# Graph layer with f32 products split in three passes: one PSUM bank per sum, the cross products first, and a pipelined LayerNorm

## What was changed

- `large` is one bank and is drained before the next block's first product; `lead` has six banks, and ScalarE fills it with one instruction of 1536 elements per unit, ahead of `a1_sb`, in place of two (1024 and 512). VectorE makes `d_sb` with one instruction in place of two.
- Per unit TensorE's order is plain, cross, leading, trailing; it was plain, leading, cross, trailing. The two plain products that were drawn ahead at a block's start are in their units again, and the last unit of all, which went as plain f32 with its load in two halves, goes like every other.
- At a block's end VectorE drains `large` right behind the last cross products, and `small` behind the last trailing ones.
- `base` is made by GpSimd with two instructions (units 10 and 12) in place of one on VectorE (unit 12).
- LayerNorm's loops are written out. The statistics of group g+1 stand between the dependent steps of group g; transposed rows have three places in PSUM in place of two and are made two groups ahead; the first unit of `adj` is loaded in two halves.

The diff, cut; new semaphores, indices and the removed TensorE, ScalarE and LayerNorm code are left out where the listing above has them.

```diff
...
-        large = ctx.enter_context(nc.psum_tensor("large", [P, 2, BM], F32))
+        rstd = sb("rstd", [P, 2, TILES_G])
+        large = ctx.enter_context(nc.psum_tensor("large", [P, BM], F32))
         small = ctx.enter_context(nc.psum_tensor("small", [P, BM], F32))
-        lead = ctx.enter_context(nc.psum_tensor("lead", [P, 5, BM], F32R))
+        lead = ctx.enter_context(nc.psum_tensor("lead", [P, SLOTS * N_SPLIT, BM], F32R))
...
-            return lead[:, bass.ds(g % 2 * 2 + k // BT, 1), k % BT * F:(k % BT + 1) * F].bitcast(F32)
+            return lead[:, g % ROWS * 2 + k // BT, k % BT * F:(k % BT + 1) * F].bitcast(F32)
...
             half = TILES_G // 2
             sp.dma_start(x_sb[:, 0:half, :], x_t[0, :, 0:half * P]).then_inc(begin_loaded, 16)
             sp.dma_start(x_sb[:, half:TILES_G, :], x_t[0, :, half * P:TILES_G * P]).then_inc(x_loaded[0], 16)
-            for u in range(UNITS):
+            half = TILES_U // 2
+            sp.dma_start(adj_sb[:, 0, 0:half, :], adj_t[0, 0, :, 0:half, :]).then_inc(begin_adj, 16)
+            load_x(1)
+            sp.dma_start(adj_sb[:, 0, half:TILES_U, :], adj_t[0, 0, :, half:TILES_U, :]).then_inc(adj_loaded[0], 16)
+            load_x(2)
+            for u in range(1, UNITS):
                 if u >= RING:
                     sp.wait_ge(unit_used, u - RING + 1)
                 load_unit(0, u)
-                for g in x_ahead.get(u, []):
-                    load_x(g)
+                if u + 2 < GROUPS:
+                    load_x(u + 2)
...
                 s = u % SLOTS
+                if u == 10:
+                    pool.wait_ge(base_loaded, i * 32 + 32)
                 pool.wait_ge(a1_ready, split_units(i, u) + 1)
                 if not (isinstance(i, int) and i == 0 and u < FIRST + SLOTS):
                     pool.wait_ge(unit_used, i * UNITS + (u - SLOTS + 1))
                 nc.gpsimd.tensor_tensor(a2_sb[:, s, 1:N_SPLIT, :], adj_sb[:, u % RING, 1:N_SPLIT, :],
                                         a1_sb[:, s, 1:N_SPLIT, :].bitcast(F32), ALU.subtract).then_inc(a2_pool, 1)
 
+            def base(i, u):
+
+                if u == 10:
+                    nc.gpsimd.tensor_scalar(base_sb[:, :], base_sb[:, :], ALPHA, 1.0,
+                                            ALU.mult, ALU.mult).then_inc(base_scaled, 1)
+                if u == 12:
+                    pool.wait_ge(base_scaled, i + 1)
+                    nc.gpsimd.tensor_tensor(base_sb[:, :], base_sb[:, :], xrow_sb[:, :],
+                                            ALU.add).then_inc(base_summed, 1)
+
             for u in range(FIRST, UNITS):
                 trailing_parts(0, u)
-            with pool.Fori(1, BLOCKS - 1) as i:
+                base(0, u)
+            with pool.Fori(1, BLOCKS) as i:
                 for u in range(UNITS):
                     trailing_parts(i, u)
-            for u in range(UNITS - 1):
-                trailing_parts(BLOCKS - 1, u)
+                    base(i, u)
...
+            def early_products(u, k0=0, k1=TILES_U):
+
+                for k in range(k0, k1):
+                    pe.wait_ge(h_ready, u * TILES_U + k + 1)
+                    if k < N_SPLIT:
+                        tile = early_h[:, u * N_SPLIT % (EARLY * SPLIT_G) + k, :]
+                    else:
+                        tile = plain_h[:, u, :]
+                    mm = nc.tensor.matmul(large[:, :], tile, adj_sb[:, u % RING, k, :],
+                                          start=(u == 0 and k == 0), stop=False)
+                if k1 == TILES_U:
+                    mm.then_inc(unit_used, 1)
+
+            def plain_product(i, u):
+
+                pe.wait_ge(adj_loaded[u % RING], i * (16 * LAPS) + 16 * (u // RING + 1))
+                nc.tensor.matmul(large[:, :], plain_h[:, u, :], adj_sb[:, u % RING, N_SPLIT, :],
+                                 start=(u == 0), stop=False)
+
+            def cross_products(i, u):
+
+                pe.wait_ge(d_ready, split_units(i, u) + 1)
+                for k in range(N_SPLIT):
+                    mm = nc.tensor.matmul(large[:, :], e_sb[:, u * N_SPLIT + k, :], d_sb[:, u % SLOTS, k, :],
+                                          start=False, stop=(u == UNITS - 1 and k == N_SPLIT - 1))
+                mm.then_inc(d_used, 1)
 
             def leading_products(i, u, first):
 
...
+                                          start=False, stop=(u == UNITS - 1 and k == N_SPLIT - 1))
+                mm.then_inc(unit_used, 1)
 
             pe.wait_ge(identity_ready, 1)
             turn(0)
-            for u in range(UNITS):
-                if u < FIRST:
-                    pe.wait_ge(adj_loaded[u % RING], 16 * (u // RING + 1))
-                    for k in range(TILES_U):
-                        pe.wait_ge(h_ready, u * TILES_U + k + 1)
-                        mm = nc.tensor.matmul(large[:, 0, :], stationary(u, k), adj_sb[:, u % RING, k, :],
-                                              start=(u == 0 and k == 0), stop=False)
-                    mm.then_inc(unit_used, 1)
-                    if u + 1 < GROUPS:
-                        turn(u + 1)
-                else:
-                    if u % len(SPLIT) == 0:
-                        pe.wait_ge(h_split, u // len(SPLIT) + 1)
-                    unit_plain(0, 0, u)
-                    unit_split(0, 0, u, u == FIRST, u == UNITS - 1)
-            with pe.Fori(0, BLOCKS // 2 - 1) as pair:
-                for odd in (1, 0):
-                    i = block_of(pair, odd)
-                    begin_block(i, odd)
-                    for u in range(2, UNITS):
-                        unit_plain(i, odd, u)
-                        unit_split(i, odd, u, False, u == UNITS - 1)
-                    pe.wait_ge(out_ready, i)
-
-            i, u = BLOCKS - 1, UNITS - 1
-            begin_block(i, 1)
-            for j in range(2, UNITS - 2):
-                unit_plain(i, 1, j)
-                unit_split(i, 1, j, False, False)
-            unit_plain(i, 1, u - 1)
-            pe.wait_ge(adj_loaded[u % RING], i * (16 * LAPS) + 16 * (u // RING + 1))
-            plain_products(1, u, 0, TILES_U // 2)
-            leading_products(i, u - 1, False)
-            trailing_products(i, u - 1, True).then_inc(end_small_ready, 1)
-            pe.wait_ge(end_loaded, 16)
-            plain_products(1, u, TILES_U // 2).then_inc(unit_used, 1)
-            cross_products(i, 1, u - 1, True).then_inc(unit_used, 1)
+            pe.wait_ge(begin_adj, 16)
+            early_products(0, 0, TILES_U // 2)
+            turn(1)
+            pe.wait_ge(adj_loaded[0], 16)
+            early_products(0, TILES_U // 2)
+            turn(2)
+            for u in range(1, FIRST):
+                pe.wait_ge(adj_loaded[u % RING], 16 * (u // RING + 1))
+                early_products(u)
+                if u + 2 < GROUPS:
+                    turn(u + 2)
+            for u in range(FIRST, UNITS):
+                if u % len(SPLIT) == 0 or u == FIRST:
+                    pe.wait_ge(h_split, u // len(SPLIT) + 1)
+                plain_product(0, u)
+                cross_products(0, u)
+                leading_products(0, u, u == FIRST)
+                trailing_products(0, u)
+            with pe.Fori(1, BLOCKS) as i:
+                for u in range(UNITS):
...
             def leading_part(i, u):
 
                 s, count = u % SLOTS, split_units(i, u) + 1
-                begun = not (isinstance(i, int) and i == 0)
+                reused = not (isinstance(i, int) and i == 0 and u < FIRST + SLOTS)
                 act.wait_ge(adj_loaded[u % RING], i * (16 * LAPS) + 16 * (u // RING + 1))
-                if begun or u >= FIRST + SLOTS:
+                if reused:
+                    act.wait_ge(a2_dve, count - SLOTS)
+                nc.scalar.activation(lead[:, s * N_SPLIT:(s + 1) * N_SPLIT, :], adj_sb[:, u % RING, 0:N_SPLIT, :],
+                                     ACT.Copy, scale=BELOW).then_inc(lead_ready, 1)
+                if reused:
                     act.wait_ge(a1_used, count - SLOTS)
                     act.wait_ge(a2_pool, count - SLOTS)
                 nc.scalar.activation(a1_sb[:, s, :, :], adj_sb[:, u % RING, 0:N_SPLIT, :],
                                      ACT.Copy, scale=BELOW).then_inc(a1_ready, 1)
-                if begun or u >= FIRST + SLOTS:
-                    act.wait_ge(a2_dve, count - SLOTS)
-                nc.scalar.activation(lead[:, s * 2:s * 2 + 2, :], adj_sb[:, u % RING, 0:2, :],
-                                     ACT.Copy, scale=BELOW).then_inc(lead01_ready, 1)
-                if begun or u >= FIRST + 1:
-                    act.wait_ge(d_ready, count - 1)
-                nc.scalar.activation(lead[:, 4:5, :], adj_sb[:, u % RING, 2:3, :],
-                                     ACT.Copy, scale=BELOW).then_inc(lead2_ready, 1)
...
+            def statistics(g, k):
+
+                if k % BT == 0:
+                    dve.wait_ge(rows_ready, g * (TILES_G // BT) + (k // BT + 1))
```

(181 more changed lines are left out.)

112 lines of the change are left out of this document (37 added, 75 removed).

## The computation

```python
def reference(x, adj, h0):           # x, h0: (8192, 128) f32; adj: (8192, 8192) f32
    h = jnp.maximum(layernorm(x, axis=-1, eps=1e-5), 0.0)    # no gain, no bias
    return x + 0.9 * (adj @ h) + 0.1 * h0
```

## Baseline

| | before |
|---|---|
| median of 3 runs | 823.57 us |
| the profiled execution, by the run's clock | 821.19 us |
| span of its trace | 819.1 us |
| TensorE busy (matmul) | 780.2 us, 95% |
| ScalarE busy | 741.1 us, 90% |
| VectorE busy | 690.0 us, 84% |
| GpSimd busy | 596.2 us, 73% |
| DMA queue, share of 16 engines | 90.6%, 348 GB/s |
| granted TensorE clock, mean | 0.998 |

### Its profile

The page is one execution under the profiler, slowest core; times in us unless marked ns, Lnnn a source line. Parts: engine busy times, 40 slices in busy tenths (PEclk is TensorE's granted clock), DMA queues, the critical chain, the costliest instruction groups (busy, mean ns, idle before and its releaser), DMA issues.

```text
span 819.1 us, 10994 instructions
## 1 busy us (share of the span) xinstructions
PE 780.2 (95%) x2847; PEld 526.8 (64%) x2847; DVE 690.0 (84%) x962; ACT 741.1 (90%) x817; POOL 596.2 (73%) x259
## 2 busy tenths in 40 slices
PE   6879999999999999999999999999999999999997
PEld 3436666766666666666766667666666666666674
DVE  4878888888888888888888888889888888888886
ACT  3679899989999899999989999898999989999894
POOL 0128787878788787787878788787778878778783
PEclk9999999999999999999999999999999999999999
DMA  9997898999999899998989999899998989989880
GB/s 358 420 375 263 310 392 328 388 344 358 358 350 396 320 382 354 345 396 326 389 318 379 359 342 398 330 383 339 358 385 327 393 320 380 354 346 400 325 332 14
DMA packets 45229, 285.39 MB, mean 348 GB/s; under 512 B 5024, under 2 KB 5024, under 8 KB 12576
## 3 DMA queue, kind: packets, MB, share of 16 engines
q1 hardware_dynamic: 45216, 285.23, 90.6%
HBM read 281.02 MB, written 4.19 MB: 348 GB/s over the span
## 4 chain that ended last, share of the span: by engine, by line
PE 71%; DVE 12%; ACT 6%; issue 5%; POOL 2%; DVEq 1%; DMA 1%; POOLq 0%; ACTq 0%; SPq 0%
PE large L270 20%; PE large L263 17%; PE small L246 16%; PE small L255 16%; DVE d_sb L486 4%; DVE a_sb L489 3%; ACT lead L385 3%; ACT a_sb L381 3%; POOL a_sb L211 2%; DVE d_sb L492 2%; DVE stats L410 1%; DMA adj_sb<-adj_t 1%; PE large L300 1%; DVEq L410 0%; DVE base_sb L461 0%
## 5 line engine op out<-in xcount | busy, mean ns | idle before, releaser
L211 POOL TENSOR_TENSOR a_sb<-adj_sb,a_sb 128x1024 fp32r<-128x1024 f32 x245 | 588.9, 2404 | 158.7 <-ACT a_sb L381 158.6
L486 DVE SCALAR_TENSOR_TENSOR d_sb<-lead,adj_sb 128x1024 fp32r<-128x1024 f32 x245 | 299.2, 1221 | 104.0 <-ACT lead L385 104.0
L381 ACT ACTIVATE a_sb<-adj_sb 128x1536 fp32r<-128x1536 f32 x245 | 363.4, 1483 | 17.4 <-issue 13.9
L246 PE MATMUL small<-a_sb,h_sb 128*128 128x512 f32 x735 | 299.8, 516 | 3.3 <-DVE base_sb L470 1.7
L270 PE MATMUL large<-adj_sb,plain_h 128*128 128x512 f32 x492 | 249.3, 593 | 0.0
L385 ACT ACTIVATE lead<-adj_sb 128x1024 fp32r<-128x1024 f32 x245 | 246.3, 1005 | 0.0
L263 PE MATMUL large<-d_sb,e_sb 128*128 128x512 f32 x735 | 212.7, 398 | 21.3 <-POOL a_sb L211 10.5
L246 PEld LDWEIGHTS small<-a_sb,h_sb 128*128 128x128 f32 x735 | 137.3, 188 | 129.3 <-issue 80.7
L255 PE MATMUL small<-a_sb,h_sb 128*128 128x512 f32 x735 | 209.3, 393 | 0.0
L263 PEld LDWEIGHTS large<-d_sb,e_sb 128*128 128x128 f32 x735 | 134.6, 188 | 65.8 <-DVE d_sb L492 36.4
L492 DVE SCALAR_TENSOR_TENSOR d_sb<-lead,adj_sb 128x512 fp32r<-128x512 f32 x245 | 167.2, 683 | 0.0
(11 more groups left out here) (30 smaller groups left out, 105.6 us busy)
## 6 DMA issues: line engine op xcount, KB each, us to landing
adj_sb<-adj_t SPq DMA_DIRECT2D x255, 1024.0 KB, 5.6
base_sb<-h_t SPq DMA_DIRECT2D x16, 256.0 KB, 5.6
xrow_sb<-x_t SPq DMA_DIRECT2D x16, 256.0 KB, 5.7
out_t<-out_sb SPq DMA_DIRECT2D x16, 256.0 KB, 5.5
x_sb<-x_t SPq DMA_DIRECT2D x7, 512.0 KB, 9.6
adj_sb<-adj_t SPq DMA_DIRECT2D x2, 512.0 KB, 5.8
x_sb<-x_t SPq DMA_DIRECT2D x2, 256.0 KB, 3.0
```

The costliest lines, as they stand in the source:

```text
L211: nc.gpsimd.tensor_tensor(a2_sb[:, s, 1:N_SPLIT, :], adj_sb[:, u % RING, 1:N_SPLIT, :], a1_sb[:, s, 1:N_SPLIT, :].bitcast(F32), ALU.subtra ...
L246: mm = nc.tensor.matmul(small[:, :], h1_sb[:, u * N_SPLIT + k, :], a1_sb[:, u % SLOTS, k, :], start=(first and k == 0), stop=False)
L381: nc.scalar.activation(a1_sb[:, s, :, :], adj_sb[:, u % RING, 0:N_SPLIT, :], ACT.Copy, scale=BELOW).then_inc(a1_ready, 1)
L486: nc.vector.scalar_tensor_tensor(d_sb[:, s, 0:2, :], lead[:, s * 2:s * 2 + 2, :].bitcast(F32), 1.0 + 1.0 / HALF, adj_sb[:, u % RING, 0:2, ...
```

## On the chip

The kernel now needs 4.0% less time.

The kernel after takes 789.95 us (median of 4 runs, 789.77 to 790.45) against 823.39 us for the kernel before measured beside it: ratio 0.9600, 95% interval 0.9579 to 0.9622, 33.4 us less. The forecast was 787 us, with a range of 780 to 798 us. The span of the profiled execution fell from 819.1 to 787.9 us, by 31.2 us; the profiled execution of the kernel before took 821.19 us, 2.2 us less than its median, so that the traces show that much less of a difference.

What follows compares the result with a forecast made beforehand. The prediction took TensorE to bound the steady state. From 823.57 us it subtracted 29 for the blocks, 6.5 for the prologue and 1 for the end, giving 787 us, range 780 to 798.

Steps and rivals of the forecast that it cites:

- The steady unit stays at 2.94 us: Steady state on TensorE: the same passes in another order, so a unit was expected to keep its 2.94 us.
- The outcome feared: Every unit: cross products drawn 0.7 us ahead wait for ScalarE and VectorE, 0.3 us each, about 861 us; slower 0.04.
- Blocks give back 1.9 us each, 29 us: Block ends: 15 blocks each regain about 1.9 us, 1.34 us from base and about 0.6 us at the change of block.
- The drains' term: Change of block: about 0.6 us more lost per block, which draining large early was to hide.
- It is GpSimd's taking over of base that gives the 1.34 us: Each block: base on VectorE takes 2.68 us and delays the cross parts; removing it was to regain 1.34 us.
- Draining large behind the cross products hides it: Block's end: draining large behind the last cross pass, 1.4 us before TensorE finishes the old block, hides both drains.
- GpSimd's base fits into its idle time: Each block: GpSimd's base, about 1.8 us, fits in its idle 0.5 us per unit, as its results are wanted last.
- The prologue gives 6.5 us: Prologue: 6 us from fewer waits for LayerNorm in the early units, and 0.5 us from the earlier first product.
- The early units: Prologue, ten units and seven transposes: 47.6 us against 40.5 us in all; 6 us of the 7 counted as won.
- The first product: Start of the prologue: the first product was to come earlier, giving 0.5 us.
- LayerNorm's pace on VectorE: Prologue: statistics in the gaps bring VectorE from 5.8 us a group to about 4.5, near TensorE's 4.3.
- The end gives 1 us: Kernel's end: about 1 us from a last unit of 2.94 us in place of 3.44 us, and a plainer drain.

## Looking back

### Why the prediction was right, and where it was not

The forecast was 787 us, in a range of 780 to 798, and the kernel took 789.95 us. The main cause of the 33.4 us is that TensorE, which sets the pace with 2.95 us a unit before and after, no longer waits for VectorE in each block: blocks shrank from 48.87 to 47.15 us, which is 16 units of just under 2.95 us. From unit 12 of the first block to unit 12 of the last the 15 blocks took 733.8 us before and 707.2 us after, 26.6 of the 31.2 us by which the span fell. Base on VectorE is where most of that wait stood, and moving base alone gave 23.0 us (822.39 to 799.41 us). But the rest of the change gives it too: with everything changed and base back on VectorE the kernel took 786.70 us, no more than with base on GpSimd and the same wait for the first block's base data out of the way (786.64 us).

Step by step:

- *The steady unit stays at 2.94 us, for the order of the products costs nothing.* Right, 2.95 us. In the kernel with base on VectorE it holds only because ScalarE now writes lead ahead of its copy to SBUF, which the prediction didn't name: with ScalarE's order of before that kernel took 900.5 us in place of 786.7. The outcome feared, cross products that wait for VectorE in most units (861 us), is thus real. Whether it comes with base on GpSimd too was not tried.
- *Blocks give back 1.9 us each, 29 us: 1.34 us for base, 0.6 for the drains.* Right in mechanism, 1.72 us a block measured. Base's share was larger than forecast: the unit it held up took 4.38 us in place of 2.95, 1.43 us more, and moving base alone took 1.45 us off a block. The drains' term was mis-sized: the rest of the change took only 0.27 us off a block, not 0.6. The first change of block alone gave more, since base on VectorE stood right before the drains there and made them 1.9 us late.
- *It is GpSimd's taking over of base that gives the 1.34 us.* This attribution failed. The move is enough by itself, but not needed beside the rest: VectorE's base takes 2.41 us there, and d is still done 0.57 us ahead of its use. The prediction took the stall for the price of an instruction; it was a want of margin. In the kernel before d was ready 0.70 us ahead of its cross products and base put it off by about 2.15 us; with the rest changed and base on VectorE the margin was 2.22 us in units without base, and base put d off by about 1.8. With the third tile of lead in one single bank again, lead and d each made with two instructions, and base on VectorE, the margin was 1.92 us, units around base still took 2.95 us, and the kernel took 799.3 us, since each change of block lost 0.84 us. So most of the margin (0.70 to 1.92 us) comes without the sixth bank; bank and joined instructions together add 0.3 us and the smooth change of block. That the 1.92 us come from the new orders is argued, not shown: ScalarE's makes lead 1.4 us earlier in a unit, but how they divide among the order of ScalarE, that of TensorE and the waits was not tried one by one.
- *Draining large behind the cross products hides it.* Right: drained behind the trailing ones, the kernel took 810.4 us, 1.17 us a block more; the estimate for that experiment was 0.8.
- *GpSimd's base fits into its idle time, as its results are wanted last.* Right in blocks 1 to 15, wrong in block 0. There GpSimd waits for the base data before the remainder of its first unit, and these data are loaded behind 16 units of adj: TensorE stood 3.65 us, and with that wait moved behind unit 15 the kernel took 786.6 us, 3.3 us less.
- *The prologue gives 6.5 us.* It gave 2.8, up to unit 12 of block 0. The missed wait is nearly all of the shortfall: with it moved behind unit 15, that unit began at 62.22 us in place of 68.33 before, 6.1 us earlier. That this is near 6.5 is partly luck, as three terms were off. The early units gave 4.7 us in place of 6: the prediction took all 7.1 us above their own pace for waits for LayerNorm, but 1.6 us of them stood in the first unit, before LayerNorm held anything up (8.70 to 13.71 us, 5.0 in place of 3.44; why it was slow is not shown), and in the kernel after the first unit is slower still (2.5 us above its pace, 8.91 to 15.68 us with one group of transposes). The first product came 0.2 us later (8.91 against 8.70 us), not 0.5 us earlier, since the half load, which is waited for, landed no sooner than the whole one. Units 10 and 11, which the prediction didn't count, took 12.0 us before and 9.6 us without the wait. LayerNorm's pace on VectorE was 5.01 us a group (25.84 to 30.85 us), not 4.5, but TensorE kept its 4.31 us a unit, with rows made two groups ahead.
- *The end gives 1 us.* It gave 0.5. From the plain product of the last block's unit 12 to the end it was 17.0 us before (802.09 to 819.1) and 15.2 after (772.74 to 787.9), but 1.4 of these 1.9 us are base's stall in that block (its unit 13 took 4.31 us, 805.04 to 809.35), which belongs to the blocks.

In the traces the terms are thus 28.0 us for the blocks (26.6 and 1.4), 2.8 for the prologue and 0.5 for the end, 5.2 us short of the forecast's 36.5, of which the missed wait is 3.3. The medians differ by 33.4 us, only 3.1 short, because the profiled execution of the kernel before was 2.2 us faster than its median; that part of the nearness says nothing about the terms.

### What to carry to other kernels

When a helper engine off the pace stalls the one that sets it once per block, ask how far ahead of its use its result is finished, and by how much the odd job shifts it: an earlier start of the chain can be worth as much as moving the job away. When the consumer's order is changed, change the producer's with it; with the cross products first and base on VectorE, ScalarE's order alone was worth 114 us. And when a job moves to another engine, its wait for data moves too: look at the first pass through the loop, where the data come late.

### What the runs showed of the hardware

- GpSimd held VectorE up where VectorE reads both inputs from SBUF. With base back on VectorE and the rest as after, base starts 0.53 us after GpSimd's operation (438.98 and 438.45 us) and takes 2.41 us; in the kernel before it starts 0.26 us after it (460.71 and 460.45 us) and takes 2.68; with five banks of lead 0.25 us after it (444.16 and 443.91 us), and 2.71. Each time it ends 0.54 to 0.56 us behind the end of GpSimd's operation. In the pipelined LayerNorm the square of eight numbers per partition takes 0.73 us when it falls on GpSimd's scaling of e, and ends with it:

```profile
26.00 0.83 POOL L200 TENSOR_SCALAR e_sb<-e_sb 128x768 fp32r<-128x768 f32 x1 [4.18 <-DVE e_sb L459]
...
26.11 0.73 DVE L421 TENSOR_TENSOR square<-rough 128x8 f32<-128x8 f32 x1
```

  In the kernel before the same square took 0.17 us. The Trainium skill, in SBUF — State Buffer, section SBUF: two separate sides, describes a pair of ports shared by the two as "an exclusive lock, not a bandwidth split", for VectorE operations with two SBUF inputs among others. By that rule most of base's 2.41 to 2.71 us is the wait for GpSimd's 2.40 us, and the traces agree, as its end follows GpSimd's; d, which reads lead from PSUM, runs beside GpSimd at its usual 1.76 us. The other direction, VectorE holding GpSimd up, no run here shows: GpSimd's next operation starts 0.15 us after ScalarE's copy is done, with base on VectorE (441.24 and 441.39 us) as without.
- After a pause TensorE was slow for some microseconds. After the idle 2.08 and 3.65 us in unit 10 the granted clock was 0.66 from 60 to 65 us, between the levels of 1.2 and 2.4 GHz in the mean, and unit 11 took 4.54 us (61.00 to 65.54) in place of 2.95. With the long wait away the clock was still 0.66 from 55 to 60 us, after the shorter 1.96 us for d, and back at 1.00 from 60 us on.
- Two half loads with a load of x between them didn't make the first half land sooner: the halves took 8.0 us from issue to landing (median), the first of them was waited for until 8.91 us, and until 9.18 us in the kernel with the first block's base later, and the whole unit had been there at 8.70 us. What held them is not shown.
